# Two graph layers on eight Trainium2 cores: the first stage opens with the value product, taken in halves of the rows

**Trace summary.** One profiled execution on the slowest core, in us unless ns is written; L12 is line 12 of the kernel. 1 busy time (PEld: TensorE's weight loads), 2 busy tenths in 40 slices (PEclk: granted clock), 3 DMA queues, 4 the chain that ended last, 5 costly groups with the idle time before them and its releaser, 6 DMA issues.

```text
span 289.5 us, 4768 instructions; the slowest of 8 cores (284.9 to 289.5 us)
## 1 busy us (share of the span) xinstructions
PE 256.6 (89%) x1398; PEld 237.4 (82%) x1398; DVE 181.2 (63%) x517; ACT 115.2 (40%) x211; POOL 108.7 (38%) x93
## 2 busy tenths in 40 slices
PE   5489999999999999999998979999999869977900
PEld 5378899889998899998987969999989859967900
DVE  2723564253755334675587978568865893659996
ACT  0453244434375421574334037333467462233220
POOL 2172058533089400295033819503050600233642
PEclk9959999999999999999999989999999997999965
DMA  6994005237101100000003110000000000000023
GB/s 142 304 303 143 0 0 182 57 94 164 44 3 13 69 0 3 0 0 3 0 0 85 37 45 2 1 0 2 0 2 2 0 0 2 0 1 2 13 97 109
DMA packets 8520, 13.93 MB, mean 48 GB/s; under 512 B 688, under 2 KB 6960, under 8 KB 8496
## 3 DMA queue, kind: packets, MB, share of 16 engines
q1 hardware_dynamic: 8496, 13.64, 16.3%
HBM read 12.06 MB, written 1.57 MB: 47 GB/s over the span
## 4 chain that ended last, share of the span: by engine, by line
PE 65%; DVE 16%; issue 9%; DMA 3%; ACT 3%; POOL 2%; DVEq 1%; SPq 1%; ACTq 0%; POOLq 0%
PE ring L676 11%; PE ring L678 11%; PE ring L677 11%; PE score L677 5%; PE score L676 5%; PE score L678 5%; PE ring L732 3%; PE ring L733 3%; PE ring L736 3%; DMA w_stage<-in_w 3%; DVE td L1261 2%; PE ring L825 2%; DVE unread L1262 1%; DVE xres L1071 1%; DVE td L1265 1%
## 5 line engine op out<-in xcount | busy, mean ns | idle before, releaser
L375 POOL TENSOR_TENSOR d_lo<-td,d_hi 128x512 fp32r<-128x512 f32 (+1 forms) x21 | 29.4, 1420 | 41.7 <-ACT d_hi L538 41.7
L381 POOL TENSOR_TENSOR td<-td,adjt 128x512 f32<-128x512 f32 x13 | 17.0, 1320 | 63.7 <-ACT td L487 63.7
L676 PE MATMUL ring<-w_hi,ht_hi 128*128 128x384 f32 x108 | 36.4, 337 | 0.0
L678 PE MATMUL ring<-w_hi,ht_lo 128*128 128x384 f32 x108 | 36.4, 337 | 0.0
L677 PE MATMUL ring<-w_lo,ht_hi 128*128 128x384 f32 x108 | 36.2, 335 | 0.0
L1201 DVE TENSOR_TENSOR mix<-ring,mix 128x512 fp32r<-128x512 f32 x24 | 15.8, 688 | 31.4 <-ACT mix L463 31.4
L676 PE MATMUL score<-ht_hi,mix 128*128 128x256 f32 (+2 forms) x96 | 31.9, 333 | 1.3 <-DVE mix L1201 1.3
L676 PE MATMUL ring<-hl_hi,d_hi 128*128 128x386 f32 x84 | 29.0, 346 | 3.2 <-ACT adjn L560 1.3
L677 PE MATMUL score<-ht_lo,mix 128*128 128x256 f32 (+2 forms) x96 | 31.6, 329 | 0.0
L678 PE MATMUL score<-ht_hi,mix 128*128 128x256 f32 (+2 forms) x96 | 31.4, 327 | 0.0
L362 POOL TENSOR_TENSOR w_lo<-w_stage,w_hi 128x1152 fp32r<-128x1152 f32 x7 | 19.2, 2743 | 31.0 <-ACT w_hi L449 31.0
(11 more groups left out here) (169 smaller groups left out, 617.6 us busy)
## 6 DMA issues: line engine op xcount, KB each, us to landing
w_stage<-in_w SPq DMA_DIRECT2D x7, 576.0 KB, 4.2
adjt<-in_adjt SPq DMA_DIRECT2D x2, 1024.0 KB, 8.1
xres<-in_x SPq DMA_DIRECT2D x8, 192.0 KB, 6.5
vec<-in_vec SPq DMA_DIRECT2D x1, 960.0 KB, 7.9
vec<-in_vec SPq DMA_DIRECT2D x1, 768.0 KB, 10.7
out<-xres SPq DMA_DIRECT2D x1, 768.0 KB, 3.5
out<-xres SPq DMA_DIRECT2D x4, 192.0 KB, 2.1
adjt<-in_w SPq DMA_DIRECT2D x1, 576.0 KB, 9.4
```

The lines of the kernel that those rows point to most:

```text
L375: pool.tensor_tensor(d_lo[:, J, 0:w], td[:, J, 0:w], d_hi[:, J, 0:w].bitcast(F32), ALU.subtract).then_inc(weight_lo, 1)
L381: pool.tensor_tensor(td[:, J, 0:S], td[:, J, 0:S], adjt[s % 2][:, J, :], ALU.mult).then_inc(weight_done, 1)
L676: pe.matmul(dst, a[0], b[0], start=start, stop=False)
L678: return pe.matmul(dst, a[1], b[0], start=False, stop=stop)
```

**Timings so far.**

| | us |
|---|---|
| median of 3 runs | 291.08 (290.76 to 291.2) |
| the profiled execution | 291.37 |
| its span, slowest core (core 0) | 289.5 |
| spans of the eight cores | 289.5, 289.0, 288.7, 288.7, 284.9, 288.2, 287.1, 287.1 |
| PE busy on core 0 | 256.6 (89%) |
| DVE, ACT, POOL busy on core 0 | 181.2, 115.2, 108.7 |

**Reference program.**

```python
h = jnp.maximum(_layernorm(x, axis=-1), 0.0)
for l in range(L):                                   # first layer, L = 2
    m_left  = jnp.einsum('bsh,oh->bso', h, W_left[l])
    m_right = jnp.einsum('bsh,oh->bso', h, W_right[l])
    u_left  = jnp.einsum('bih,bjh->bij', h, m_left) / temper
    u_right = jnp.einsum('bih,bjh->bij', h, m_right) / temper
    u = u_left * adj_tri + u_left * diag_mask + u_right * jnp.swapaxes(adj_tri, 1, 2)
    delta_exp_u = jnp.exp(u) * adj
    attention = delta_exp_u / (jnp.sum(delta_exp_u, axis=2, keepdims=True) + 1e-10)
    h_lin = jnp.einsum('bsh,oh->bso', h, W_lin[l]) + b_lin[l]
    h = jax.nn.relu(_layer_norm(jnp.matmul(attention, h_lin), ln_a[l], ln_b[l]))
x = x + h
# second layer: softmax attention of relu(layernorm(x)) with three value products, layernorm, relu, residual
```

**Modification.** Five edits, all in the opening of stage 0:

- Loads: SP issues blocks 0 and 2 of x, and ACT's queue blocks 1 and 3. Once block 0 has landed, the value weight (weight 2) follows in three chunks of 192 KB, two on SP and one on ACT's queue, then the vector `V_LIN`, weight 0, weight 1, and only then x of graph 1.
- ACT runs a small copy at once, then splits the three chunks, normalises block 0, splits the features by halves of the rows (256 columns), and splits weights 0 and 1 after that. POOL splits the chunks after DVE has normalised, then weights 0 and 1.
- PE: 26 warm-up matmuls instead of 18; transposes of blocks 1, 0 first, then 2, 3, into other halves of the score banks; then `first_values`, the value product of stage 0, first rows 0 to 255 and then rows 256 to 511. The product is gone from its old place between `edge_scores_first` and `transposes(1)`.
- DVE adds the bias to the values early, then takes statistics, scale and normalisation of graph 1 in one go, ahead of the low parts of "ml". `mirror_adj(0)` stands between the low parts of "ml" and "mr".
- `edge_scores_first` of stage 0 does the right half of block 0 whole and then that of block 1, not chunk by chunk in turn; it waits for the last low part of "mr" ahead of both.

The diff, cut to its core:

```diff
-WARM_UP = 18
+WARM_UP = 26
+    add("hl", 0, range(NB))
     for s in range(4):
         add("ml", s, range(NC))
...
-        add("hl", s, range(NB))
+        if s > 0:
+            add("hl", s, range(NB))
         add("t", s + 1, range(NC))
...
# SP
-            for b in range(NB):
+            for b in range(0, NB, 2):
                 load_x(0, b)
+            sp.wait_ge(x_loaded[0][0], 16)
+            for k in (0, 2):
+                sp.dma_start(stage_of(2)[:, k, :], w_in[0, 2, k * P:(k + 1) * P, :]).then_inc(first_w_loaded[k], 16)
+            sp.dma_start(vec[:, V_LIN, :], vec_in[:, V_LIN, :]).then_inc(lin_loaded, 16)
             load_w(0)
+            load_w(1)
             for b in range(NB):
                 load_x(1, b)
-            load_w(1)
-            load_w(2)
             load_adj(0)
...
# POOL
-            for n in range(3):
-                split_w(n)
+            pool.wait_ge(xhat_ready_dve, NB - 1)
+            for k in range(NC):
+                pool.wait_ge(first_w_hi, k + 1)
+                pool.tensor_tensor(w_lo[:, 2, k, :], stage_of(2)[:, k, :], w_hi[:, 2, k, :].bitcast(F32),
+                                   ALU.subtract).then_inc(first_w_lo, 1)
+            split_w(0)
+            split_w(1)
+            values_lo(0, "hl", hl_hi[0], hl_lo[0])
...
# ACT
-            split_w(0)
+            for b in range(1, NB, 2):
+                act.dma_start(xres[0][:, b, :], x_in[0, b * P:(b + 1) * P, :]).then_inc(x_loaded[0][b], 16)
+            act.wait_ge(const_done, 1)
+            act.activation(pt[:, 3, 0:P], minus_r[:, :].bitcast(F32), ACT.Copy)
+            act.wait_ge(x_loaded[0][0], 16)
+            act.dma_start(stage_of(2)[:, 1, :], w_in[0, 2, P:2 * P, :]).then_inc(first_w_loaded[1], 16)
+            for k in range(NC):
+                act.wait_ge(first_w_loaded[k], 16)
+                act.activation(w_hi[:, 2, k, :], stage_of(2)[:, k, :], ACT.Copy).then_inc(first_w_hi, 1)
             pre_norm(0, xhat)
             for k in range(NC):
-                feature_hi(0, k)
+                act.wait_ge(half_full, max(2, k + 1))
+                act.activation(ht_hi[0][:, k, 0:S // 2], first_half(0, k), ACT.Relu).then_inc(half_hi, 1)
+            for k in range(NC):
+                act.wait_ge(ring_full, max(2, k + 1))
+                act.activation(ht_hi[0][:, k, S // 2:S], first_half(1, k), ACT.Relu).then_inc(ht_hi_done, 1)
+            split_w(0)
             split_w(1)
-            split_w(2)
+            values_hi(0, "hl", hl_hi[0])
...
# PE
+            def first_values():
+
+                for pair, hi_done, lo_done in (((0, 1), half_hi, half_lo), ((2, 3), ht_hi_done, ht_lo_done)):
+                    for k in range(NC):
+                        pe.wait_ge(first_w_hi, k + 1)
+                        pe.wait_ge(hi_done, k + 1)
+                        for b in pair:
+                            pe.matmul(bank("hl", 0, b)[:, 0:H], feat(0, k, b * P, (b + 1) * P)[0], weight(2, k)[0],
+                                      start=k == 0, stop=False)
...
+                if s == 0:
+                    pe.wait_ge(mixed_lo, mixed_number(s, "mr", NC - 1) + 1)
+                    for J in range(2):
+                        edge_right(s, J, range(NC))
+                    return
...
             transposes(0)
+            first_values()
             for s in range(4):
...
# DVE
             pre_norm(0, xhat)
-            last = first_stats(1)
-            features(0)
...
+            dve.wait_ge(lin_loaded, 16)
+            values_bias(0, "hl", V_LIN)
+            finish(pre_scale(first_stats(1)))
+            pre_norm(1, xfirst1)
...
```

More of the change, by code:

```diff
@@ L185, in gnn_kernel @@
         adj_loaded = [sem(f"adj_loaded{x}") for x in range(2)]
+        lin_loaded = sem("lin_loaded")
+        first_w_loaded = [sem(f"first_w_loaded{k}") for k in range(NC)]
+        first_w_hi = sem("first_w_hi")
+        first_w_lo = sem("first_w_lo")
+        half_full = sem("half_full")
+        half_hi = sem("half_hi")
+        half_lo = sem("half_lo")
         w_hi_done = sem("w_hi_done")
@@ L244, in bank, with first_half @@
         def bank(name, s, k=0):
-            if (name, s) == ("t", 0):
-                return score[k]
             return ring[JOBS[name, s, k] % 4]
+        def first_half(half, k):
+            return score[2 * half + k // 2][:, (k % 2) * (S // 2):(k % 2 + 1) * (S // 2)]
         def stage_of(n):
@@ L254, in w_number, with w_splits @@
             return 3 * (s // 2) + slot
+        def w_splits(n):
+            return n + 1 if n < 2 else n
         def weights_done(s, J):
@@ L420, in _ @@
                 weights_lo(s, 1)
-                values_lo(s, "hl", hl_hi[x], hl_lo[x])
+                if s > 0:
+                    values_lo(s, "hl", hl_hi[x], hl_lo[x])
                 if s == 1:
@@ L496, in upper_scores @@
                 if I == 0 and s == 4:
-                    act.wait_ge(w_lo_done, 9)
+                    act.wait_ge(w_lo_done, w_splits(8))
                 elif I == 0:
@@ L618, in _ @@
                 weight_hi_of(s, 1)
-                values_hi(s, "hl", hl_hi[x])
+                if s > 0:
+                    values_hi(s, "hl", hl_hi[x])
                 for k in range(NC):
@@ L719, in wait_weight @@
             def wait_weight(s, slot):
-                pe.wait_ge(w_lo_done, w_number(s, slot) + 1)
+                pe.wait_ge(w_lo_done, w_splits(w_number(s, slot)))
             def mix_keys(s, name, slot):
@@ L783, in values_outer @@
                             m.then_inc(ring_full, 1)
+            def first_values():
[6 more added lines that the diff above has]
+                                      start=k == 0, stop=False)
+                    for k in range(NC):
+                        pe.wait_ge(first_w_lo, k + 1)
+                        for b in pair:
+                            pe.matmul(bank("hl", 0, b)[:, 0:H], feat(0, k, b * P, (b + 1) * P)[0], weight(2, k)[1],
+                                      start=False, stop=False)
+                    for k in range(NC):
+                        pe.wait_ge(lo_done, k + 1)
+                        for b in pair:
+                            m = pe.matmul(bank("hl", 0, b)[:, 0:H], feat(0, k, b * P, (b + 1) * P)[1], weight(2, k)[0],
+                                          start=False, stop=k == NC - 1)
+                            if k == NC - 1:
+                                m.then_inc(ring_full, 1)
             def context(q, bs=range(NB)):
@@ L814, in transposes @@
                 src = xfirst1 if s == 1 else xhat
-                order = range(NB) if s in (2, 3) else (1, 2, 0, 3)
+                order = range(NB) if s in (2, 3) else (1, 0, 2, 3) if s == 0 else (1, 2, 0, 3)
                 for b in order:
@@ L824, in transposes @@
                             wait_bank("t", s, k)
-                        m = pe.transpose(bank("t", s, k)[:, b * P:(b + 1) * P], src[:, b, k * P:(k + 1) * P], ident[:, :])
+                        dst = (first_half(b // 2, k)[:, (b % 2) * P:(b % 2 + 1) * P] if s == 0 else
+                               bank("t", s, k)[:, b * P:(b + 1) * P])
+                        m = pe.transpose(dst, src[:, b, k * P:(k + 1) * P], ident[:, :])
+                        if s == 0 and b == order[1]:
+                            m.then_inc(half_full, 1)
                         if b == order[-1]:
@@ L914, in _ @@
                 edge_scores_first(s)
-                values(s, "hl", 2)
+                if s > 0:
+                    values(s, "hl", 2)
                 if s < 3:
@@ L1240, in mask_of @@
                 elif J == 0:
[L1242 removed]
+                    dve.wait_ge(first_w_lo, NC)
                 mark(dve.copy_predicated(right[:, lo:hi], low[:, :].bitcast(I32), left[:, lo:hi]))
@@ L1307, in _ @@
             pre_norm(0, xhat)
-            last = first_stats(1)
-            features(0)
+            for k in range(NC):
+                dve.wait_ge(half_hi, max(2, k + 1))
+                dve.scalar_tensor_tensor(ht_lo[0][:, k, 0:S // 2], first_half(0, k), 0.0,
+                                         ht_hi[0][:, k, 0:S // 2].bitcast(F32), ALU.max, ALU.subtract
+                                         ).then_inc(half_lo, 1)
+            for k in range(NC):
+                dve.wait_ge(ht_hi_done, max(2, k + 1))
+                dve.scalar_tensor_tensor(ht_lo[0][:, k, S // 2:S], first_half(1, k), 0.0,
+                                         ht_hi[0][:, k, S // 2:S].bitcast(F32), ALU.max, ALU.subtract
+                                         ).then_inc(ht_lo_done, 1)
+            dve.wait_ge(lin_loaded, 16)
+            values_bias(0, "hl", V_LIN)
+            finish(pre_scale(first_stats(1)))
+            pre_norm(1, xfirst1)
             for s in range(4):
@@ L1343, in _ @@
                     continue
+                if s == 0:
+                    mirror_adj(0)
                 mixed_lo_of(s, "mr")
-                if s == 0:
-                    finish(pre_scale(last))
```

(8 more changed lines are left out.)

9 lines of the change are left out of this document (4 added, 5 removed).

**Outcome.** New time over old: 0.9837, so faster.

| | before | after |
|---|---|---|
| median us | 291.14 (290.76 to 291.2, 4 runs) | 286.29 (285.63 to 287.05, 4 runs) |
| ratio | | 0.9837, 95% interval 0.9806 to 0.9868 |
| profiled execution | 291.37 | 285.63 |
| span of the slowest core | 289.5 (core 0) | 283.9 (core 2) |

The forecast of 285.6 was 0.7 us too low, inside its range. In some runs two to four cores of one die show a mean granted clock of 0.80 to 0.88 and the time is 304 to 310 us; the medians and ratios here leave those runs out. Timed again beside later variants, the changed kernel took 286.08 (285.93 to 286.65).

A forecast was written before the change was run, and what follows sets the result against it. PE is busy without a gap from 21 us, so the opening and the passage to stage 1 decide. Gain 6.24 - 0.4 = 5.8, less 0.3, is 5.5: span 284.0, profiled 285.9, median 285.6 us, range 284.3 to 287.9.

The forecast's parts named there:

- The clock holds, "ml" takes 6.25: Opening on PE: full clock expected, "ml" 6.25 us instead of 8.30; the rival of a falling clock had 0.10.
- Eight rounds are 1.6 us: PE's warm-up: eight more rounds take 1.5 to 1.7 us, so it ends at 10.9 on core 0.
- Block 3 is issued 0.9 earlier, so x is normalised at 10.0: Loads of x: two queues save 0.9 us of issue time, so normalisation starts at 10.0 instead of 10.94.
- with no gain at all: Loads of x: if two queues bring nothing, the forecast sum would be 0.4 us worse.
- The warm-up, not x, releases the transposes: First transposes on PE: the warm-up's end holds them, costing 0.4 us on core 0, up to 1.3 on the slowest.
- Inside the product the later parts have cover: Value product: POOL's low chunks are there at 12.1, 13.0 and 13.9; PE wants the first at 13.5, the last at 14.2.
- Weight 0: Ahead of "ml": PE released near 18.1, slack 0.9, cost 0, upper bound 1.5; the rival that it is late had 0.11.
- DVE's block, slack 0.7, cost 0: DVE's 6.2 us for graph 1 ahead of "ml"'s low parts leaves 0.7 before PE's second tile of "mr".
- The hole that the product leaves: Passage from stage 0 to 1: masks and exponentials lose cover, smallest slack 1.6 us, cost 0; rival of partly covered gain 0.07.
- "mr" at 25.3: Start of "mr" on core 0: 19.04 + 6.25 = 25.3 against 24.89, so 0.4 us later.
- The remainder of 258.5: From the start of "mr" to the end on die 0: 258.5 us, the former 264.7 shrinking by the product.
- The sum for core 0: Gain on the profiled execution: 6.24 - 0.4 = 5.8 us, less 0.3 for small new releases and another slowest core.

The follow-up runs named there:

- experiment 1: The changed kernel with 18 warm-up rounds instead of 26; median 286.08 us, ratio to before 0.9843.
- 2: The kernel before with 26 warm-up rounds instead of 18 and nothing else; 290.04 us, ratio 0.9982.
- experiment 3: The changed kernel without POOL's wait for DVE's normalised rows ahead of the low chunks of the value weight; 288.88 us.
- 10: The changed kernel with low-feature pass before low-weight pass, DVE's graph 1 normalisation behind "ml"'s low parts, and 18 warm-up rounds instead of 26; 285.5 us.
- 4: The changed kernel with x and all three chunks of the value weight issued by SP alone; 286.62 us.
- Experiment 5: The changed kernel with the second and third pass of the value product exchanged, low features ahead of low weight; 286.56 us, ratio 0.9838.
- move_alone: Also experiment 7: the kernel before with weight 2 loaded and split first, whole, and the value product ahead of "ml"; 293.74 us, ratio 1.0092.
- 11: The changed kernel with the value weight's loads issued at once, without waiting for the first block of x; 286.61 us in one run.
- experiment 6: The kernel before with a small copy as ACT's first instruction, so its table load comes early; 291.48 us, ratio 1.0019.

**Why the prediction was right, and where its steps were not.**

- **The clock holds, "ml" takes 6.25: right** (6.28, clock 1.00), 2.0 us of the gain. The reason given, that the 26 rounds fill the hole, was half wrong: with 18 rounds the time is the same (experiment 1), and the rounds without the rest gain nothing that can be measured (2). They do keep the hole short, and a hole of 2.3 us or more was followed by a fall on some cores (3, 10), while on others one of up to 2.8 us wasn't (1). Why the clock holds is in part open.
- **Eight rounds are 1.6 us: 0.9 too little on core 0.** The warm-up ended there at 11.85 instead of 9.31, and not at 10.9 (0.7 to 2.9 later than before over the cores).
- **"Block 3 is issued 0.9 earlier, so x is normalised at 10.0": wrong.** 10.88 on core 0, as before (10.94). Two queues did issue their two blocks each in 0.9 us, where one took 1.80 for four, but the last block came no sooner, and with one queue the statistics start no later (4). The Trainium skill (DMA: Bandwidth & Descriptors, "Issuing engines are not separate DMA queues") says that a second issuer saves only the time of issuing. The traces agree. The sum "with no gain at all", 0.4 worse, was the one to take.
- **"The warm-up, not x, releases the transposes": wrong on seven cores.** There the transposes start 0.6 after the first normalised block begins, as before; only on core 0, after 0.80, did the warm-up hold them up, by some 0.2. Both x and the end of the warm-up came about 0.9 later than thought, so the transposes of core 0 start at 11.68 against 10.9 forecast. Some of that was made good behind them: first product at 13.02 against 12.5 (12.60 to 13.76 over the cores against 12.5 to 13.4).
- **"Inside the product the later parts have cover": the step that failed most.** It had DVE's third block done and POOL started at 11.2, the last chunk out at 13.9 and wanted at 14.2. With x no earlier DVE was done at 12.13 and POOL started at 12.34, and its chunks took 0.99 each and not 0.9. The last is out at 15.30, 1.4 later than forecast, and PE wants it at about 14.8, only 0.6 later. With the restart that costs 0.8 to 0.9 us on every core (7.03 instead of 6.24 on core 0). The forecast had it at 0. Experiment 5 shows the size, experiment 3 why the wait can't just be dropped.
- **Weight 0: right.** Its low part is out at 18.13, "ml" starts at 20.05 without a wait. Forecast 17.9.
- **"DVE's block, slack 0.7, cost 0": wrong by 1.0.** DVE starts the block 1.03 after the value product, not 0.7, because the biases of two blocks of values come due together (1.02 us for both); and one of its small operations, 0.17 us long before, takes 0.88 at 23.54, beside POOL's low parts of the values. The low parts of "ml" start 7.87 after "ml" does, and PE stands 0.2 to 0.3 us in the second tile.
- **The hole that the product leaves, cost 0: right.** No wait of PE before the scores of blocks 2 and 3 or "ml" of stage 1 is in the profile after; between 38.74 and 45.81 PE runs through. From the transposes to "ml" of stage 1 it is 7.07 us, as before (50.23 - 43.17 = 7.06).
- **"mr" at 25.3: 1.0 too early** (26.33; 26.0 to 27.2 over the cores).
- **The remainder of 258.5: found 257.2 on core 0**, which hides 0.37 of new loss under 1.6 of a late fall of the clock that the profile before had and the profile after had not. The ruler itself had that fall in it: it was read on cores 0 and 2, 264.6 and 264.8, while core 1 had 264.1 and the cores of die 1, by the same working, 263.0 to 263.3. The agreement within 0.2 us was one between two cores of the same die that both had the late fall. After, all cores have 256.6 to 257.2, and 263.0 to 263.3 less 6.24, with the new 0.2 to 0.4 added, is 256.9 to 257.5. In `move_alone` it is 258.8 to 259.1 on die 0, which is 264.7 - 6.24 and its 0.6 for the mask.

The sum for core 0 was 5.8; without the late fall it is 4.4, for the 1.0 at "mr" and the 0.4 behind it. The allowance of 0.3 taken off the sum covered a fifth of that. The medians are 4.85 apart. That the profiled execution took 285.63, near the 285.9 forecast for it, is luck: the late fall that went away covers what the opening fell short. The frame (span = start of "mr" plus a constant) held, with a constant that is 1.6 us uncertain. Of its two slacks that failed, one hung on x being normalised at 10.0, the other on DVE starting the block sooner and with nothing beside it.

The gain itself was ascribed to the product's move. The numbers are the same, but the reading has to be narrower: with the old opening, the same order costs 0.9% (experiment 7, in a variant with a wait of its own). What gains is a first product at 13 instead of 16.6, which the move makes possible, and a clock that stays up. What part of those 3.6 us belongs to the chunks behind x, to the halves, to the passes ordered by need and to the table load wasn't tried one by one; the second queue and the hold on the weight bring nothing that shows (4, 11), and the table load alone (6) brought nothing in the kernel before, because there it sends POOL into DVE's way on most cores.

**What to carry to other kernels.**

Where PE is busy without a gap from some point on, the opening is the whole question: ask what is the least input with which PE can do real work, load that first in pieces, and order the passes of the first product by when each operand is ready. When a stall is removed, look for the engine that stands just behind it before reading "no gain" as "no stall": here the 0.7 us taken from the product showed in the time only once DVE's block behind it was out of the way too. And compare medians or undisturbed cores, since a late fall of the clock on one core took up to 1.6 us here, more than most of these edits.

**What the runs showed of the hardware that was not expected.**

- A small DVE operation (128x4, 0.16 us) takes 0.78 to 0.85 us while POOL runs a 128x384 subtraction (experiment 3), and three 128x384 normalisations take 3.56 instead of 1.26 beside a POOL subtraction of 1152 columns (experiment 6); POOL's time hardly changes (2.80 against 2.62, and 2.94 against 2.96).
- After a first idleness of PE of 1.0 to 2.8 us the clock held on all eight cores when dense work followed at once (experiment 1); after one of 1.6 to 3.1 us and up to two more holes it fell on seven of eight (before). A single hole of 2.3 to 3.0 us was followed by a fall on four cores (experiments 3 and 10), where holes of up to 2.8 us elsewhere were not.
- Splitting x over two queues, and holding other loads back until its first block has landed, both left the start of its last block's statistics between 6.9 and 8.2 us.
